# Eight-head graph attention: row sums of the exponentials written to the score banks in PSUM, and a new order of calls

**Profiler page.** One profiled execution on the slowest core, in us unless ns is written; L12 is line 12 of the kernel. 1 busy time (PEld: TensorE's weight loads), 2 busy tenths in 40 slices (PEclk: granted clock), 3 DMA queues, 4 the chain that ended last, 5 costly groups with the idle time before them and its releaser, 6 DMA issues.

```text
span 224.8 us, 6525 instructions; the slowest of 8 cores (223.7 to 224.8 us)
## 1 busy us (share of the span) xinstructions
PE 213.4 (95%) x2335; PEld 181.6 (81%) x2335; DVE 185.3 (82%) x501; ACT 191.1 (85%) x724; POOL 145.8 (65%) x162
## 2 busy tenths in 40 slices
PE   6897999999999999999999999999999999989991
PEld 2595988987897999898988899799988889868740
DVE  1452697887999598879989989999999999889995
ACT  4579999999999999799989999899969889977211
POOL 3037773665678368759478648957674757869742
PEclk9999999999999999999999999999999999999998
DMA  6991521010101010010100100010000000010112
GB/s 128 311 284 63 100 89 51 0 46 5 50 1 47 3 49 3 3 47 3 50 0 4 48 3 0 3 47 4 0 4 37 13 0 3 1 51 0 50 48 93
DMA packets 5072, 9.80 MB, mean 44 GB/s; under 512 B 560, under 2 KB 944, under 8 KB 5040
## 3 DMA queue, kind: packets, MB, share of 16 engines
q1 hardware_dynamic: 5040, 9.38, 14.4%
HBM read 7.28 MB, written 2.10 MB: 42 GB/s over the span
## 4 chain that ended last, share of the span: by engine, by line
PE 59%; ACT 15%; POOL 8%; DVE 7%; issue 5%; DMA 3%; SPq 1%; POOLq 0%; DVEq 0%
PE ring L380 13%; PE ring L433 10%; ACT probs L794 9%; PE ring L458 9%; PE scores L423 7%; PE ring L396 6%; PE ring L446 5%; POOL probs L1426 4%; PE scores L409 3%; PE ring L520 3%; DMA adj<-in_adj 3%; ACT pT L808 3%; PE ring L361 1%; DVE neg_max L1058 1%; PE scores L483 1%
## 5 line engine op out<-in xcount | busy, mean ns | idle before, releaser
L1426 POOL TENSOR_TENSOR probs<-probs,inv_denom 128x512 f32<-128x512 f32 x64 | 65.7, 1045 | 50.0 <-DVE inv_denom L1064 49.8
L794 ACT ACTIVATE probs<-scores,neg_max 128x128 f32<-128x128 f32 x256 | 94.9, 444 | 1.6 <-DVE neg_max L1058 1.6
L794 ACT ACTIVATION_READ_ACCUMULATOR probs<-scores,neg_max 128x1 f32 x256 | 72.1, 282 | 0.0
L1058 DVE TENSOR_REDUCE neg_max<-scores 128x4 f32<-128x512 f32 x64 | 40.7, 683 | 8.1 <-PE scores L423 7.9
L808 ACT COPY pT<-ring 128x512 f32<-128x512 f32 x64 | 37.2, 648 | 8.6 <-PE ring L433 8.6
L433 PE MATMUL ring<-ident,probs 128*128 128x128 f32 x256 | 35.2, 277 | 1.7 <-POOL probs L1426 1.6
L433 PEld LDWEIGHTS ring<-ident,probs 128*128 128x128 f32 x256 | 28.2, 140 | 6.3 <-issue 2.5
L423 PEld LDWEIGHTS scores<-kT,qT 32*128 32x128 f32 x512 | 16.7, 186 | 4.9 <-issue 4.7
L423 PE MATMUL scores<-kT,qT 32*128 32x128 f32 x512 | 19.8, 284 | 0.2 <-ACT kT L779 0.2
L446 PE MATMUL ring<-pT,v 128*32 128x128 f32 x512 | 19.3, 279 | 0.2 <-ACT pT L808 0.2
L446 PEld LDWEIGHTS ring<-pT,v 128*32 128x32 f32 x512 | 11.9, 109 | 5.9 <-ACT pT L808 2.4
(11 more groups left out here) (157 smaller groups left out, 581.9 us busy)
## 6 DMA issues: line engine op xcount, KB each, us to landing
x_turned<-in_x_turned SPq DMA_DIRECT2D x8, 256.0 KB, 3.6
x_in_A<-in_x SPq DMA_DIRECT2D x8, 256.0 KB, 3.2
out<-result SPq DMA_DIRECT2D x7, 256.0 KB, 2.0
stage_A<-in_w_A SPq DMA_DIRECT2D x4, 256.0 KB, 5.7
stage_B<-in_w_B SPq DMA_DIRECT2D x2, 512.0 KB, 9.2
later_rows<-in_later_rows SPq DMA_DIRECT2D x1, 388.0 KB, 10.8
first_rows<-in_first_rows SPq DMA_DIRECT2D x1, 256.0 KB, 7.5
stage_conv<-in_w_conv SPq DMA_DIRECT2D x1, 256.0 KB, 10.8
```

What stands on the lines that cost most here:

```text
L794: last = nc.scalar.activation(probs[s][:, b, h, :], scores[g][:, slot * P:(slot + 1) * P], ACT.Exp, bias=neg_max[s][:, g, slot:slot + 1], ...
L1058: nc.vector.tensor_reduce(neg_max[u % 2][:, g, :], scores[g][:].rearrange("p (n k) -> p n k", k=P), AX_X, ALU.max, negate=True).then_inc(m ...
L1426: tt(probs_, probs_, by, ALU.mult).then_inc(probs_ready[b * FC + c], 1)
```

**Starting point.**

- time, median of 3 runs: 226.77 us (226.59 to 226.84)
- profiled execution, span of the slowest core: 224.8 us (cores 223.7 to 224.8)
- TensorE busy: 213.4 us, 95%
- TensorE weight loads busy: 181.6 us, 81%
- ScalarE busy: 191.1 us, 85%
- VectorE busy: 185.3 us, 82%
- GpSimd busy: 145.8 us, 65%

**Reference program.**

```python
def _softmax_attention(x, Wq, Wk, Wv, Wo):      # layers 0 and 1, masked by adj
    scores = jnp.einsum('bhqd,bhkd->bhqk', q, k) / jnp.sqrt(jnp.float32(HD))
    attn = jax.nn.softmax(masked(scores), axis=-1)
    out = jnp.einsum('bhqk,bkhd->bqhd', attn, v).reshape(b, n, d)
    return out @ Wo + bo
...
    output = jnp.einsum('nm,bmo->bno', norm_adj, jnp.einsum('bni,io->bno', x, weight)) + bias   # layer 2
    out = jnp.max(jax.nn.relu(A[:, :, None, :] + (C - A)[:, :, :, None]), axis=-1)               # layer 3
```

**Patch.** The row sums of the exponentials go to the score banks in PSUM, into column 0 of the 128x128 block that was just read, in place of the SBUF tile denom, for both graphs. VectorE's reciprocal reads them from there, with a stride of a block. The exponentials of the second graph wait for the reciprocal of the first graph's sums, so all eight blocks of the first graph come ahead of any of the second's. The next unit's mask (by TensorE, and by ScalarE for bank 3) and the products at the end that use a score bank wait for both reciprocals. The four score banks become one tensor. The order of the calls is new on TensorE, ScalarE, VectorE and GpSimd; the sizes and the number of the computing calls stay. What is cut from the diff is more of the same: calls that change places.

```diff
@@ -44,6 +44,7 @@
 LEAD = 3
 WARM_UP = 8
 SEEDED = range(3, 4)
+IN_PSUM = (0, 1)
 STORE_LAG = 6
 PLAIN = 15
 LAST_LAG = 6
@@ -159,7 +160,8 @@
         rstd_n = {s: [sb(f"rstd_{s}{n}", [P, NB]) for n in range(2 if s == "D" else 1)] for s in norm_of}
         result = [sb(f"result{n}", [P, NB, D]) for n in range(2)]
 
-        scores = [ctx.enter_context(nc.psum_tensor(f"scores{g}", [P, 512], F32)) for g in range(GROUPS)]
+        score_banks = ctx.enter_context(nc.psum_tensor("scores", [P, GROUPS, 512], F32))
+        scores = [score_banks[:, g, :] for g in range(GROUPS)]
         ring = [ctx.enter_context(nc.psum_tensor(f"ring{n}", [P, 512], F32)) for n in range(RING_BANKS)]
 
 
@@ -282,6 +284,18 @@
             of = bank(what, u, part)[:]
             return of if u != last_unit else of.rearrange("p (c b t) -> p c b t", c=FC, b=NB)[:, :, part, :]
 
+        def sum_of(u, b, c, g):
+
+            if b in IN_PSUM:
+                at = (c * NB + b) * P
+                return scores[g][:, at:at + 1]
+            return denom[u % 2][:, b, c * GROUPS + g:c * GROUPS + g + 1]
+
+        def sums_of(u, b):
+            if b in IN_PSUM:
+                return score_banks[:].rearrange("p g (c b k) -> p c g b k", c=FC, b=NB)[:, :, :, b, 0]
+            return denom[u % 2][:, b, :].rearrange("p (c g) -> p c g", c=FC)
+
         def heads_and_scale(u, b, c):
 
             heads = slice(c * GROUPS, (c + 1) * GROUPS)
@@ -322,6 +336,8 @@
             def keep_warm(products):
 
                 pe.wait_ge(exp_done[0], NB * (last_unit + 1))
+                for b in IN_PSUM:
+                    pe.wait_ge(inv_ready[b], last_unit + 1)
                 for _ in range(products):
                     mm(scores[0][:], warm_up[:, 0:P], warm_up[:], start=True, stop=True)
 
@@ -401,6 +417,9 @@
 
                 if u == 0:
                     pe.wait_ge(masks_ready, 1)
+                else:
+                    for b in IN_PSUM:
+                        pe.wait_ge(inv_ready[b], u)
                 for g in range(GROUPS):
                     if u > 0 and g in SEEDED:
                         continue
@@ -473,6 +492,8 @@
                 s, key = {"proj": "B", "conv": "C"}[what], (what, u, part)
                 to = scores[tail_bank[key]]
                 pe.wait_ge(exp_done[tail_bank[key]], NB * (last_unit + 1))
+                for b in IN_PSUM:
+                    pe.wait_ge(inv_ready[b], last_unit + 1)
                 pe.wait_ge(resid_ready[s], units[u][1] + 1 + (part if s == "C" else 0))
                 for b in graphs(u, part):
                     mm(to[:, b * D:(b + 1) * D], ident[:], resid(s, units[u][1])[:, b, :], start=True, stop=False,
...
             values(last_unit - 1)
             mix(last_unit - 2)
+            pool_product(last_unit - 4)
             output(last_unit - 1)
             convolve(last_unit - 2)
+            project_v(last_unit)
             probs_transpose(last_unit, 1)
+            probs_transpose(last_unit, 0)
+            mix(last_unit - 1)
+            values(last_unit)
+            convolve(last_unit - 1)
+            output(last_unit)
+            probs_transpose(last_unit, 2)
+            probs_transpose(last_unit, 3)
+            pool_product(last_unit - 2)
+            values(last_unit, 1)
+            output(last_unit, 1)
+            mix(last_unit)
+            convolve(last_unit)
+            mix(last_unit, 1)
             keep_warm(1)
-            probs_transpose(last_unit, 0)
-            pool_product(last_unit - 4)
+            pool_product(last_unit - 1)
+            convolve(last_unit, 1)
             keep_warm(1)
-            mix(last_unit - 1)
-            project_v(last_unit)
-            probs_transpose(last_unit, 2)
-            convolve(last_unit - 1)
-            probs_transpose(last_unit, 3)
-            values(last_unit)
-            values(last_unit, 1)
-            output(last_unit)
-            output(last_unit, 1)
-            pool_product(last_unit - 2)
+            pool_product(last_unit)
             keep_warm(2)
-            mix(last_unit)
             keep_warm(2)
-            convolve(last_unit)
-            pool_product(last_unit - 1)
-            mix(last_unit, 1)
             keep_warm(2)
-            convolve(last_unit, 1)
+            pool_product(last_unit, 1)
             keep_warm(5)
-            pool_product(last_unit)
             keep_warm(1)
-            pool_product(last_unit, 1)
+
+
 
...
@@ -789,11 +811,13 @@
                 s = u % 2
                 if b == 0:
                     act.wait_ge(max_ready[g], u + 1)
+                elif IN_PSUM:
+                    act.wait_ge(inv_ready[0], u + 1)
                 for c in range(FC):
                     h, slot = c * GROUPS + g, c * NB + b
                     last = nc.scalar.activation(probs[s][:, b, h, :], scores[g][:, slot * P:(slot + 1) * P], ACT.Exp,
                                                 bias=neg_max[s][:, g, slot:slot + 1],
-                                                accum_out=denom[s][:, b, h:h + 1])
+                                                accum_out=sum_of(u, b, c, g))
                 last.then_inc(exp_done[g], 1)
 
             def seed_scores(u, g):
@@ -801,6 +825,8 @@
                 if u == 0:
                     return
                 act.wait_ge(exp_done[g], NB * u)
+                for b in IN_PSUM:
+                    act.wait_ge(inv_ready[b], u)
                 nc.scalar.copy(scores[g][:], mask[units[u][0]][:].rearrange("p a b -> p (a b)")).then_inc(seeded[g], 1)
 
             def save_probs(u, n):
...
             def step(u):
-                if is_unit(u - 1, "A"): exps(u - 1, 1, 0)
-                if is_unit(u - 1, "A"): exps(u - 1, 1, 2)
...
+                if is_unit(u - 1, "B"): exps(u - 1, 1, 2)
+                if is_unit(u, "B"): seed_scores(u, 3)
                 if is_unit(u - 1, "B"): exps(u - 1, 1, 0)
-                if is_unit(u - 1, "B"): exps(u - 1, 1, 1)
...
-                if is_unit(u - 1, "B"): exps(u - 1, 1, 2)
-                if is_unit(u - 1, "B"): exps(u - 1, 1, 3)
...
                 if is_unit(u, "A"): seed_scores(u, 3)
-                if is_unit(u - 1, "A"): exps(u - 1, 1, 3)
...
-                if is_unit(u, "B"): seed_scores(u, 3)
...
                 if is_unit(u, "A"): exps(u, 0, 2)
...
+                if is_unit(u, "A"): exps(u, 0, 1)
+                if is_unit(u, "A"): exps(u, 0, 0)
...
                 if is_unit(u, "A"): exps(u, 0, 3)
...
-                if is_unit(u, "A"): exps(u, 0, 1)
...
-                if is_unit(u, "B"): exps(u, 0, 1)
-                if is_unit(u, "A"): exps(u, 0, 0)
...
+                if is_unit(u, "B"): exps(u, 0, 0)
...
                 if is_unit(u, "B"): exps(u, 0, 3)
+                if is_unit(u, "A"): exps(u, 1, 0)
+                if is_unit(u, "B"): exps(u, 0, 2)
+                if is_unit(u, "B"): exps(u, 0, 1)
+                if is_unit(u, "A"): exps(u, 1, 2)
...
+                if is_unit(u, "B"): exps(u, 1, 3)
+                if is_unit(u, "B"): exps(u, 1, 1)
                 if is_unit(u, "A"): exps(u, 1, 1)
-                if is_unit(u, "B"): exps(u, 0, 2)
...
-                if is_unit(u, "B"): exps(u, 0, 0)
...
+                if is_unit(u, "A"): exps(u, 1, 3)
...
@@ -1061,7 +1089,8 @@
             def invert(u, b):
                 for g in range(GROUPS):
                     dve.wait_ge(exp_done[g], NB * u + b + 1)
-                nc.vector.reciprocal(inv_denom[u % 2][:, b, :], denom[u % 2][:, b, :]).then_inc(inv_ready[b], 1)
+                nc.vector.reciprocal(inv_denom[u % 2][:, b, :].rearrange("p (c g) -> p c g", c=FC), sums_of(u, b)
+                                     ).then_inc(inv_ready[b], 1)
 
 
...
             def step(u):
...
-                if is_unit(u - 1, "B"): invert(u - 1, 0)
...
+                if is_unit(u - 1, "A"): invert(u - 1, 1)
...
+                if is_unit(u - 1, "B"): invert(u - 1, 1)
...
-                if is_unit(u - 1, "B"): invert(u - 1, 1)
-                if is_unit(u - 1, "A"): invert(u - 1, 1)
...
                 if is_unit(u, "A"): invert(u, 0)
...
+                if is_unit(u, "B"): invert(u, 0)
...
```

More of the change, by code:

```diff
@@ L574, in _ @@
             values(0)
+            project_v(1)
+            output(0)
             project(2, 0, "q")
-            output(0)
-            project_v(1)
+            fold_bias()
             project(2, 1, "k")
-            fold_bias()
+            project_v(2)
             score_mask(2)
-            probs_transpose(1, 1)
             score(2, 0)
@@ L586, in _ @@
             probs_transpose(1, 0)
+            probs_transpose(1, 1)
             probs_transpose(1, 3)
+            transpose_input(3)
             probs_transpose(1, 2)
             values(1)
-            project_v(2)
-            transpose_input(3)
+            project(3, 1, "k")
             transpose_graph()
@@ L609, in step @@
+                if is_unit(u, "A"): score(u, 2)
+                if is_unit(u, "A"): score(u, 3)
```

(199 more changed lines are left out.)

187 lines of the change are left out of this document (83 added, 104 removed).

**After the run.** Change in run time: +8.4%.

The changed kernel takes 245.39 us (245.29 us for the fastest run) against 226.8 us for the kernel before: 1.084 times as long, with a 95% interval of 1.081 to 1.086. The profiled execution has a span of 243.5 us on its slowest core. Times are medians of executions in which no group of cores was held to a low granted clock (0.82 to 0.88, and a time 3 to 10% longer), as some executions of several of these kernels were.

A forecast was written before the change was run, and what follows sets the result against it. TensorE was taken to set the time between 25 and 140 us, ScalarE the end from about 180 to 198. Terms 0.6 - 0.4 + 0.7 + 1.0 = 1.9 us less gave 224.9 us, 8 in 10 for 221.0 to 229.2 us.

The forecast's parts named there:

- in the middle the effects of the change sit under TensorE: Middle: both effects hidden by TensorE; earlier calls, where ScalarE's delays stretch products, may give back about 0.7 us.
- The rival: 16 units: reciprocals queued behind 0.7 us VectorE calls cost 0.25 us a unit, giving 229 us; slower had chance 0.35.
- The read of a sum: Chain's last 45 us: some 0.04 us a head, upper bound of saving; at most 0.9 us, 0.6 us taken.
- The end: Last 20 us, mostly serial norms: last value projection and last products come forward, spare products go behind; 1 us less.

**Why the prediction was wrong.**

**The outcome.** 224.9 us were forecast, with 229.2 us as the upper bound; the change measured 245.39 us against 226.8 us. The main cause is that the new order places VectorE's layer-norm calls on SBUF operands at times when GpSimd works on SBUF in calls of over 1 us, and VectorE is held up: the same 501 VectorE instructions took 209.3 us in place of 185.3 us. With the changed kernel's long scaling call (1083 ns, 512 columns) replaced by five short ones (263 ns each, 160 columns in all; the other columns stay unscaled), GpSimd as busy as ever and nothing moved, VectorE fell back to 186.8 us and the kernel to 228.83 us. That is 16.6 of the 18.6 us. On cores that kept the full clock the median spans are 240.8 us in the changed kernel, 225.7 us with the pieces and 224.1 us in the kernel before: 15.1 of 16.7 us.

**The forecast was that in the middle the effects of the change sit under TensorE, and that the whole gets 1.9 us shorter: this step failed.** Its sum has no term for VectorE's own calls; it took their durations of the old order over to the new one, without a reason. A call's length is no property of the call alone. z_A took 476 to 485 ns in the kernel before, all 16 times; in the changed one the seven calls that began while GpSimd was in a scaling took 1143 to 1258 ns, the four beside its residual sum (resid_B) 1373 to 1487 ns, and the other five 472 to 474 ns. TensorE, busy without a break from 60 to 140 us before, then idled 3.1 to 3.6 us in every 40. In the order of the calls one could read this ahead: norm_inside and the normalise calls come close behind a reciprocal, and the reciprocal is what starts the scaling. The trace of before already had samples: x_in_B averaged 623 ns where the least was about 400, and x_in_C took 740 to 924 ns beside a GpSimd call of 1.27 us.

The Trainium skill, page "SBUF — State Buffer", section "Who interferes with whom", states that a VectorE instruction with two SBUF inputs contends with a GpSimd instruction that reads SBUF, and so does one in a mode that uses both ports. The traces agree for the calls on wide tiles: with two SBUF operands, centred took 2.10 us for two calls under a 2.22 us pair of scalings and 0.87 us without, while z_B, with one operand in PSUM, stayed at 678 to 692 ns under GpSimd calls, and the row maxima, which read PSUM, at 675 to 691 ns. The section "SBUF: two separate sides" of that page of the Trainium skill says that whoever starts first holds the shared pair for its whole instruction. For GpSimd's calls of over 1 us that is what the trace shows: 40 of the 43 VectorE calls that began within one ended 0.15 or 0.28 us after its end. It holds the other way round too, as one of GpSimd's short pieces, 235 ns otherwise, took 415 to 434 ns where it began early within z_A or centred. For GpSimd's calls on two columns the measurement differs and decides: most of them last 690 to 880 ns, and centred, z_A and the x_in calls that lay wholly within one took 401 to 482 ns, no longer than alone.

**The rival was that a reciprocal queued behind a VectorE call holds up ScalarE and the next mask, for 229 us: the mechanism exists, in another kernel.** With the sums in PSUM and the waits but the old order, the kernel took 248.57 us, and ScalarE waited 11.8 us ahead of its exponentials and 3.8 us ahead of its mask copies for reciprocals. So the price named, 0.25 us a unit, was too small for the old order: it was 1.0 us a unit in ScalarE's waits alone. The new order does hide these waits: 2.5 and 2.2 us are left in the changed kernel. But the new places of VectorE's calls that came with it brought the contention.

**The read of a sum was estimated at 0.04 us, as the most that PSUM could save: right in size, and in part by luck.** From one exponential to the next in an unbroken series the median is 345 ns in the kernel before, 342 ns in the new order with the sums in SBUF, 301 ns in the changed kernel and 301 ns in the old order with the sums in PSUM. That is 41 to 44 ns a head, a little over the bound that was called an upper one, and 11 us of ScalarE's time over 256 heads. The estimate gave 0.31 us to the exponential alone; with the sum in PSUM the exponential and the read together take less than that. Little of the saving reached the end: in the new order the sums in PSUM, with their waits, make the kernel 2.3 us faster (247.67 to 245.39 us), because the row maxima set its pace: ScalarE waits 14.2 us for them.

**The end was expected to get 1 us shorter by its new order: about right, and lost in the rest.** From the first row maximum of the last unit but one to the end the kernel before takes 44.9 us, the changed one 43.9 us, and the new order with the sums in SBUF 44.3 to 44.9 us, so that it is not shown how much of it the order alone gives. The middle, the eleven units from 3 to 14, went from 134.0 to 145.3 us, and to 133.9 us with the scaling in pieces. The rest is at the start: unit 3 begins 8.4 us later, and 3.9 us later with the pieces. In the changed kernel the first row maximum comes at 15.7 us in place of 12.4. Of these 3.3 us, 0.8 us is the landing of the graph (9.99 in place of 9.23 us). Another 0.9 us is a mask call of VectorE that takes 1.34 us in place of 0.43; it ran beside a GpSimd call (9.77 to 11.04 us) and ended 0.29 us after it. The last 1.6 us is TensorE's first masks and scores, which take 1.75 and 2.04 us in place of 1.04 and 1.10, at a granted clock of 0.51 from 12 to 14 us. On a core that kept the full clock they took 1.04 and 1.17 us and the first row maximum came at 13.0 us. With the pieces the slowest core has such a stretch as well (span 227.0 us), and the seven others take 225.5 to 226.0 us, so about 1 us of the 2 us that are left against the kernel before is this clock. On those seven unit 3 still begins some 3 us later than in the kernel before; no run isolates why.

**What to carry to other kernels.**

When calls change places between VectorE and GpSimd, price each pair that will now overlap, not each call by its old mean: here a VectorE layer-norm call with its operands in SBUF, beside a long GpSimd call on SBUF, waited for it, and a 0.48 us call became one of 1.1 to 1.5 us. Keep such calls away from what starts GpSimd, and give that time to calls that read PSUM. Short GpSimd calls freed VectorE, but the five of this case did 160 of 512 columns: one began every 0.2 us, so all 512 columns would take 16 of them and, by an estimate from that, some 3 us in place of 1.04. No run shows that cutting up the whole job pays. An engine whose busy time grows with an unchanged number of instructions is the sign to look for, and a fix has to reach the calls ahead of every hand-over on the path: with one VectorE call moved, a removal of 10.5 of 24 us of hold-up gave back about 3 us.

**What the runs showed of the hardware that was not expected.**

- VectorE's layer-norm calls with one SBUF tensor and two per-row scalars (x_in_C, x_in_D) are held up as much as those with two tensors: one x_in_D call of each pair took 1125 to 1184 ns under GpSimd's scaling, in the first six units of that layer, against 406 to 415 ns in the kernel before. The statistics calls, with one SBUF tensor and no scalars, kept 370 to 430 ns (377 to 433 in the kernel before), also where GpSimd worked the whole time.
- GpSimd's calls on two columns (the inverse roots, mostly 690 to 880 ns) do not hold VectorE up: x_in_D took 407 to 414 ns in the kernel before when it lay wholly under them. It is long calls on wide tiles that do.
- A call of 32 columns on GpSimd took 230 to 248 ns undisturbed and one of 512 about 1040 ns. VectorE's calls that met the short ones were held up by at most about 0.1 us (x_in_C 512 to 517 ns, the first z_A of a pair 540 to 544 ns).
- Where ScalarE writes the sum of an exponential matters: 41 to 44 ns a head less in PSUM than in SBUF, in either order of the calls (345 to 301 ns from one exponential to the next in the old order, 342 to 301 ns in the new).
